# A gated attention and expert block: context chunks loaded between the x tiles, statistics and late weight tiles reordered

## The diff under test

The first two chunks of `ctx` are loaded between the tiles of `x`. VectorE takes the statistics of tile 2 later in its list and swaps one rounding with a copy. TensorE takes the column sums of chunk 0 between two products, and flips the first half of A one step earlier. The late weight tiles go first halves before second halves within each group. The cut of the exponent reads its mask from a tile.

```diff
@@ tables
-    late = [("W", o, i) for o in range(2, O // P) for i in range(NH)] + [("B", 0, 0), ("B", 0, 1)]
-    flips = [("q1", t) for t in range(MT)] + [("cols", 0, 0), ("rows", 0), ("bounds", 0), ("cols", 0, 1)]
-    flips += early[:5] + [("bounds", 1), early[5], ("ln", 0, 0), early[6], ("ln", 0, 1)] + late[:3]
+    late = [("W", o, i) for tiles in group_tiles[1:] for i in range(NH) for o in tiles]
+    late += [("B", 0, 0), ("B", 0, 1)]
+    flips = [("q1", t) for t in range(MT)] + [("cols", 0, 0), ("rows", 0), ("bounds", 0), early[0], ("cols", 0, 1)]
+    flips += early[1:5] + [("bounds", 1), early[5], ("ln", 0, 0), early[6], ("ln", 0, 1)] + late[:3]
@@ SyncE, loads
-            for t in range(MT):
-                load_x(t)
-            for n in range(CPB + 2):
+            load_x(0)
+            load_x(1)
+            load(0)
+            load_x(2)
+            load(1)
+            load_x(3)
+            for n in range(2, CPB + 2):
                 load(n)
@@ GpSimd
+            nc.gpsimd.memset(exponent_bits[:, :], EXPONENT_BITS).then_inc(s_ident, 1)
@@ VectorE, cut_bounds
-                nc.vector.tensor_scalar(top[0:1, 1, 0:n].bitcast(U32), top[0:1, 0, 0:n].bitcast(U32),
-                                        EXPONENT_BITS, None, ALU.bitwise_and).then_inc(bounds_cut, 1)
+                nc.vector.tensor_tensor(top[0:1, 1, 0:n].bitcast(U32), top[0:1, 0, 0:n].bitcast(U32),
+                                        exponent_bits[:, 0:n], ALU.bitwise_and).then_inc(bounds_cut, 1)
@@ VectorE, list
             ln_moments(0, 1, (1,))
-            half_stats(0, 2, 0)
             round_q1(0)
-            ln_moments(0, 2, (1,))
             copy_q1T(0)
             round_q1(1)
+            half_stats(0, 2, 0)
             round_ctx(0)
+            ln_moments(0, 2, (1,))
             copy_q1T(1)
             round_ctx(1)
             half_stats(0, 3, 0)
             round_q1(2)
             ln_moments(0, 3, (1,))
+            round_ctx(2)
             copy_q1T(2)
-            round_ctx(2)
             round_ctx(3)
@@ TensorE, second_half
                     if b == 0 and k2 == 2:
                         spread_bounds(0)
+                        pe.wait_ge(x1_part, MT - 1)
+                        flip_weight(early[0])
@@ TensorE, list
-            pe.wait_ge(s_ident, 4 + 2 * (GP > G))
+            pe.wait_ge(s_ident, 5 + 2 * (GP > G))
...
             product_chunk(0, (0, 1))
+            row_sums(0, (0, 1))
+            column_step(0, 0)
             product_chunk(1, (0, 1))
-            row_sums(0, (0, 1))
+            column_step(0, 1)
             flip_q1(2)
-            column_step(0, 0)
-            column_step(0, 1)
...
-            second_half(0, {1: lambda: flip_early(0, 4)})
+            second_half(0, {1: lambda: flip_early(1, 4)})
...
-                    combined(t, 1, late[6:12], halves={0: [late[4]], 1: [late[5]]})
-                    combined(t, 2, late[12:], {6: lambda: flip_hw(t)}, {0: [late[10]], 1: [late[11]]})
+                    combined(t, 1, late[6:12], halves={0: [late[2]], 1: [late[5]]})
+                    combined(t, 2, late[12:], {6: lambda: flip_hw(t)}, {0: [late[8]], 1: [late[11]]})
```

More of the change, by code:

```diff
@@ L187, in gated_block @@
         mhalf = sb("mhalf", [P, 1])
+        exponent_bits = sb("exponent_bits", [1, 3], U32)
         prm = sb("prm", [P, 8])
```

## The computation

```python
def fake_quant(x, s, z):
    return (jnp.clip(jnp.round(x / s + z), 0.0, 255.0) - z) * s

# block 1: layer norm, quantised product with the context, gate
x = x + tanh(g_xattn) * matmul(fake_quant(layernorm(x), s1, z1), fake_quant(ctx, s2, z2))
# block 2: layer norm, base product and experts, gate
f = layernorm(x)
base = einsum('bsd,od->bso', f, W_base) + b_base
gate = softmax(f @ W_gate.T)
thr = sigmoid(f @ W_thr + b_thr) * 0.125
w = relu(gate - thr); w = w / sum(w)          # a sum of 0 counts as 1
h = einsum('nd,erd->ner', f, A_w)
moe = einsum('ner,ne,eor->no', h, w, B_w) * 2.0
x = x + tanh(g_ffn) * (base + moe)
```

## The kernel as it stood

| | |
|---|---|
| Time, median of 3 (lowest to highest) | 176.43 us (176.32 to 176.94) |
| Profiled execution | 176.45 us, its span 174.6 us |
| TensorE busy | 163.7 us (94%) |
| VectorE, ScalarE, GpSimd busy | 116.0, 95.4, 62.7 us |
| Granted TensorE clock | 1.00 over the span |
| TensorE busy from 14 to 24 us | 9.13 of 10 us |
| TensorE busy from 61 to 175 us | 110.04 of 114 us |
| VectorE busy from 34 to 48.5 us | 14.06 of 14.5 us |
| First cut of the exponent (VectorE, L900) | 0.84 us, at 28.64 |

### Profiler output for the unedited kernel

The page is one execution under the profiler, slowest core; times in us unless marked ns, Lnnn a source line. Parts: engine busy times, 40 slices in busy tenths (PEclk is TensorE's granted clock), DMA queues, the critical chain, the costliest instruction groups (busy, mean ns, idle before and its releaser), DMA issues.

```text
span 174.6 us, 2931 instructions
## 1 busy us (share of the span) xinstructions
PE 163.7 (94%) x1034; PEld 102.5 (59%) x1039; DVE 116.0 (66%) x293; ACT 95.4 (55%) x135; POOL 62.7 (36%) x95
## 2 busy tenths in 40 slices
PE   3889899999789999999999999999999999999992
PEld 3774444677466666665554445575675666666471
DVE  0899679699968878999799873779524424412403
ACT  2379896889968678996894015305350350300300
POOL 3452754780161062452330587218220410310320
PEclk9999999999999999999999999999999999999999
DMA  5999999999956002951803600230905404402003
GB/s 202 355 378 389 365 407 413 376 386 389 387 191 120 0 0 120 124 105 35 223 0 124 120 0 0 54 70 0 229 13 158 88 0 148 93 4 120 0 0 120
DMA packets 28542, 27.52 MB, mean 158 GB/s; under 512 B 19815, under 2 KB 21095, under 8 KB 28528
## 3 DMA queue, kind: packets, MB, share of 16 engines
q1 hardware_dynamic: 28514, 27.34, 49.9%
q10 hardware_dynamic: 14, 0.00, 0.0%
HBM read 18.42 MB, written 4.19 MB: 130 GB/s over the span
## 4 chain that ended last, share of the span: by engine, by line
PE 59%; DVE 21%; DMA 5%; issue 4%; POOL 4%; ACT 4%; SPq 1%; DVEq 0%; POOLq 0%; ACTq 0%
PE bank L1267 13%; PE bank L1269 13%; PE bank L1268 13%; PE bank L1123 10%; DVE st L778 5%; DMA ring<-in_ctx_dram 5%; DVE WTl L860 3%; DVE q L806 3%; PE bank L1224 2%; ACT q2u L576 2%; DVE xs L959 2%; PE bank L1291 2%; PE bank L1292 2%; PE bank L1293 2%; POOL xs L513 1%
## 5 line engine op out<-in xcount | busy, mean ns | idle before, releaser
L1267 PE MATMUL bank<-WTh,lnT 128*128 128x384 f16 (+3 forms) x192 | 63.0, 328 | 1.7 <-DVE WTl L860 1.7
L1269 PE MATMUL bank<-WTh,lnT 128*128 128x384 f16 (+3 forms) x192 | 62.8, 327 | 0.0
L1268 PE MATMUL bank<-WTl,lnT 128*128 128x384 f16 (+3 forms) x192 | 62.8, 327 | 0.0
L525 POOL TENSOR_TENSOR xs<-xs,tb 128x1024 f32<-128x1024 f32 x8 | 19.1, 2387 | 38.0 <-ACT xs L593 38.0
L1123 PE MATMUL bank<-q,q1T 128*128 128x512 bf16 x124 | 29.4, 379 | 0.6 <-DVE q1T L767 0.3
L1267 PEld LDWEIGHTS bank<-WTh,lnT 128*128 128x128 f16 x192 | 18.8, 98 | 15.0 <-DVE WTl L860 2.2
L1269 PEld LDWEIGHTS bank<-WTh,lnT 128*128 128x128 f16 x192 | 18.8, 98 | 12.7
L513 POOL TENSOR_TENSOR xs<-xs,colbc 128x512 f32<-128x512 f32 x16 | 20.0, 1273 | 14.6 <-DVE xs L852 11.7
L1268 PEld LDWEIGHTS bank<-WTl,lnT 128*128 128x128 f16 x192 | 18.8, 98 | 10.8
L778 DVE BATCH_NORM_STATS2 st<-xs 128x6 f32<-128x512 f32 x32 | 20.8, 681 | 4.5 <-DMA xs<-in_x_dram 4.5
L1123 PEld LDWEIGHTS bank<-q,q1T 128*128 128x128 bf16 x128 | 12.0, 98 | 15.2 <-issue 0.7
(11 more groups left out here) (131 smaller groups left out, 233.2 us busy)
## 6 DMA issues: line engine op xcount, KB each, us to landing
ring<-in_ctx_dram SPq DMA_DIRECT2D x16, 512.0 KB, 10.9
xs<-in_x_dram SPq DMA_DIRECT2D x8, 512.0 KB, 7.5
ring<-in_L_ffn_W_base_dram SPq DMA_DIRECT2D x8, 512.0 KB, 12.7
out_dram<-xs SPq DMA_DIRECT2D x7, 512.0 KB, 2.8
ring<-in_L_ffn_A_w_dram SPq DMA_DIRECT2D x1, 512.0 KB, 12.3
ring<-in_L_ffn_B_w_dram SPq DMA_DIRECT2D x1, 512.0 KB, 16.7
tb<-in_L_ffn_b_base_dram SPq DMA_DIRECT2D x1, 512.0 KB, 15.6
out_dram<-xs SPq DMA_DIRECT2D x2, 128.0 KB, 2.0
```

Of the source, the lines that this page charges most:

```text
L525: nc.gpsimd.tensor_tensor(xs[:, t, :], xs[:, t, :], tb[:, :], ALU.add).then_inc(xb_ready, 1)
L1267: mm(o, hi, wh, start=(k == 0), stop=False, skip_group_check=True)
L1268: mm(o, hi, wl, start=False, stop=False, skip_group_check=True)
L1269: ins = mm(o, lo, wh, start=False, stop=(k == KT - 1), skip_group_check=True)
```

## Expected

An engine relay bounds the first 49 us, then nearly always busy TensorE, so a shift there reaches the end almost whole. 2.0 - 1.58 - 0.2 = +0.2 us gave 176.7 us, range 175.2 to 178.2.

## Measured

Run time went up by 1.0%.

The changed kernel takes 178.66 us in the median (177.82 to 180.92), the kernel before, run beside it, 176.82 us (176.32 to 177.47). The ratio is 1.010, with a 95% interval of 1.0073 to 1.0128: slower by 1.0%, some 1.8 us. The execution at 180.92 us counts as a slow one and is left out of the ratio. The profiled execution is the fastest one, at 177.82 us with a span of 175.9 us, 1.3 us over the span of before.

A forecast was written before the change was run, and what follows sets the result against it.

The forecast's parts named there:

- q1 tile 2 starts near 16.0, 2.7 us late: ScalarE: tile 2's second half statistics start 3.8 us later on VectorE; less a slack of 1.0, q1 tile 2 starts 2.7 later.
- Tile 3 absorbs its wait of 0.50, so 2.2 are left, and 2.0 near 37 us: ScalarE's wait of 0.50 before q1 tile 3 absorbs delay, leaving 2.2 us; 2.0 expected to be left around 37 us.
- A cheaper cut of the exponent, inside the 2.0: The exponent's cut gets cheaper; counted inside the 2.0 us of delay, with no size of its own.
- The wait of 1.58 before piece 1 goes: TensorE, tile 0: piece 1 needs only the third late split, ending near 46.9, not the fifth; saves 1.58 us.
- Piece 2 loses another 0.2: TensorE: with the new order of late weight tiles, piece 2 loses a small wait, about 0.2 us.
- The reloading gives little: Loads: ScalarE had waited only 0.64 us for ctx chunk 0, so little gain; nothing entered in the sum.
- On the slow side, TensorE could lose its granted clock in the longer gaps: TensorE, idle in longer gaps from 13 to 20 us, could lose its full clock and need 178 us or more.

## Looking back

### Why the prediction was wrong

The prediction was 176.7 us, within 0.5% of the kernel before; measured is 178.66 us, slower by 1.0%, and over the top of the range (178.2). Its sum was +2.0 for a late tile 2, -1.58 for a wait that goes and -0.2 for a smaller one, +0.2 in all. The trace shows +1.27, the median +1.84. The steps that failed: tile 3's wait was to absorb part of the delay (0.48 us short), the new cut of the exponent was to be cheaper (0.35), of the 1.78 that pieces 1 and 2 were to give back only 1.56 came (0.22), and the reloading, which stands in the sum with nothing, has costs; what is left, 0.6, lies in executions that were not traced.

**Main cause.** VectorE takes tile 2's statistics behind the copy of q1 tile 0, for which it stands idle 1.28 us, and ScalarE gets to q1 tile 2 at 15.84 us instead of 13.27. With the old loads, this order and TensorE's idle stretch filled with matmuls whose result is not used, the kernel still took 177.89 us; with loads and statistics both put back, 175.31 us: 2.58 us lie between them. In the traces the delay is 2.48 us when the first bounds are spread, and all of it reaches the end.

- *q1 tile 2 starts near 16.0, 2.7 us late.* Right: 15.84, 2.57 late, read from the wait for the flip, the four operations behind the copy and the slack of 1.0 on ScalarE.
- *Tile 3 absorbs its wait of 0.50, so 2.2 are left, and 2.0 near 37 us.* This step failed by size. Tile 3's wait was still 0.40, since the second half of its statistics stands behind the rounding of q1 tile 2 in VectorE's list and moved with it, from 15.24 to 17.72 us: q1 tile 3 came 2.49 late. At the bounds it was 2.48. The wait was a product of the same chain and no slack against it.
- *A cheaper cut of the exponent, inside the 2.0.* It is not cheaper: 0.83 us against 0.84 for the first, and 0.69 against 0.14 for the second. From the bounds to the experts' part, the kernels with the whole change need 30.2 us, the one with the weight order alone 29.86. That is 0.35 lost again. In the trace the weight split behind the second cut is late and TensorE waits 0.37 for it; no run isolates the cut. Nor could the first one get cheaper by its form: in both kernels it ends within 0.02 us of the GpSimd operation that was running when it started.
- *The wait of 1.58 before piece 1 goes.* Right: the weight order alone gave 1.56 us in the trace and took the kernel to 175.05 us.
- *Piece 2 loses another 0.2.* It did not. A wait of 0.15 went, but TensorE then waited 0.44 at the flips of B for ScalarE's regrouping.
- *The reloading gives little.* The wait for the first ctx chunk (0.64 us) went, but ScalarE then stood idle for 2.84 us before q1 tile 2, and the reloading has costs. First, x tile 2 lands later: with the statistics put back under the changed loads, VectorE waited until 10.71 for it and the kernel took 178.84 us. So the old place was no longer to be had, and undoing one half of the change could not mend it. Second, in two profiled executions with the changed loads a four-byte parameter landed 0.6 to 0.7 us late and held up the flip of q1 tile 0, on which tile 2's statistics now hang. With TensorE's idle stretch filled in both, the kernel took 179.03 us with the parameter in its place and 177.55 with it spread later.
- *On the slow side, TensorE could lose its granted clock in the longer gaps.* Named as a risk, and the traces of two variants show it. With the old loads and the new statistics, the clock fell from 1.00 to 0.50 (1.2 of 2.4 GHz) after TensorE had been idle for 1.82 us, and 14 matmuls that compute nothing used, put there, took the kernel from 179.08 to 177.89 us. The Trainium skill, in "TensorE: Matmul & The Clock Gate", section "What's actually happening", says that the half rate is the default and that activity releases it; the trace agrees, with 0.50 after the idle stretch and 1.00 with it filled.

The trace's account is 2.48 - 1.56 + 0.35 = +1.27 us, as the experts' part of tile 0 shows (62.23 against 60.96). The other 0.6 of the median stands in executions of the changed kernel that were not traced: three with a mean clock of 0.988 to 0.990 took 178.13 to 178.79 us, and one at 1.00 took 179.22. Taking both the late parameter and the idle stretch out brought the median from 178.66 to 177.55 us, and the highest execution of twelve was 177.87, so these two hold it. Either edit alone gave nothing (179.03 us with the stretch filled, 179.14 with the parameter spread later, where the mean clock was 0.99 in all six executions), so how the 0.6 divides between them is open.

### What to carry to other kernels

An operation that is moved behind a wait for another engine inherits all that can be late there; read what that wait hangs on, back to the smallest transfer, and not only its length in one trace. When a later wait in the same chain looks like slack, ask whether its releaser moves with the delay: if it does, nothing is absorbed. Where two parts of a change lean on each other (a load order and the place of what reads it), undo them together as well as one by one, since each alone may leave the time as it is. And before an instruction is replaced by a cheaper form, look at what the other engines ran during it: a length that ends with another engine's operation is a wait, which the new form may keep.

### What the runs showed of the hardware that was not expected

- The same idle stretch of 1.82 us on TensorE brought the granted clock to 0.50 in the kernel with the old loads and in no stretch of the changed kernel's profiled execution. The two differ in what went before. In the changed kernel six small matmuls took 0.85 us at 12.87; they took 0.50 us at 12.37 with the old loads, and at 12.49 with the parameters spread later, the two kernels whose clock fell. The granted clock reads 1.00 at all three places, so in the first microseconds that column does not tell the pace at which matmuls ran.
- A transfer of four bytes, issued at 2.7 us on ScalarE's queue among transfers of 512 KB, was waited for until 8.1 to 8.2 us in two profiled executions with the changed loads, while the matmul that reads it started at 7.4 to 7.5 in the other profiled executions with it in that place. The Trainium skill, in "DMA: Bandwidth & Descriptors", section "Queues, rings and completion order", says that a DMA engine takes turns between its queues by whole packets. No run here shows that this is what made it late.
- A bitwise AND of two tensors of 1 x 1 on VectorE took 0.69 us at 40.25 and 0.15 us at 48.97 in the same execution. The first started inside a GpSimd operation (39.66 to 40.93 us, a TENSOR_TENSOR of 128 x 512) and ended at 40.94; during the second GpSimd was idle. With the constant in the instruction it had taken 0.14 us inside such an operation (37.24 to 38.52). The cut of three elements took 0.83 or 0.84 us in both forms, and each time ended with the GpSimd operation that was running. The same holds in all nine traces with the new form and, for the cut of three elements, in the two with the old one: each ended within 0.02 us of GpSimd's operation. No run took GpSimd's operation away, so that it holds the cut is read from these ends and not tested.
